# One norm stage in place of four: joining, normalizing, adding x, normalizing again and splitting by groups of four row tiles

### What is the reference?

```python
# L1 (second layer), its end: Y is kept by the kernel as base + za
Y = X + Z
L1 = (Y - Y.mean(-1)) * rsqrt(Y.var(-1) + 1e-5) * gamma + beta
x = x + L1                                   # x_from/X below is x before this sum
h = jnp.maximum(_layernorm(x, axis=-1), 0.0)
# L2: adj = dinv * ((A + A.T)/2 + eye) * dinv; y = (A @ adj) @ h
x = x + L2(h)
h = jnp.maximum(_layernorm(x, axis=-1), 0.0)
# L3: the weight is normalized by its mean and standard deviation and rounded to levels
w_norm = (weight - mean(weight)) / std(weight, ddof=1)
weight_q = _weight_quant(w_norm, wgt_alpha, 3)
x = x + L3(h, weight_q)
```

### Which lines change?

One stage `norms` takes the place of `add_normed` and `norm_scale_split`. It goes through the 16 tiles by four groups of four: in step s VectorE joins group s and takes its statistics, norms group s-1 (two fused operations for each tile) and takes its second statistics, folds the scales of group s-2 and makes the low parts of group s-3. GpSimd adds beta to x ahead of that, ScalarE takes roots and makes the ReLU and the high parts. The sum stays in SBUF in `y`, so its store, `reload` and the DRAM tensor `x2` are gone; the parts lie in the room of X, and the output of the row spreading in that of `term`. The weights are quantized in `spread_rows`: VectorE's first half of it ahead of the low part of tile 0, its second half ahead of that of tile 8, and ScalarE's root ahead of tile 2.

```diff
@@ -1065,54 +1065,57 @@
-def spread_rows(nc, sem, tag, dims, A_T, hi, lo, out_hi, out_lo, row_scale, add_self=None):
-
-
-
+def spread_rows(nc, sem, tag, dims, A_T, hi, lo, out_hi, out_lo, row_scale, quantized):
     N, D, NT = dims
     with Memory(nc) as m:
         o32 = m.sb(f"o32{tag}", [P, 2, D])
         o_ps = [m.ps(f"o_ps{tag}{i}", [P, D]) for i in range(2)]
         mm, o_ready, hi_done, lo_done = (sem(f"{n}{tag}") for n in ("sr_mm", "sr_ready", "sr_hi", "sr_lo"))
+        load, pool_part, act_part, dve_parts = quantize_weights(nc, sem, m, *quantized)
         block = m.block()
+
+        @block.sync
+        def _(sp):
+            load(sp)
+
+        @block.gpsimd
+        def _(pool):
+            pool_part(pool)
         @block.tensor
         def _(pe):
-            for i in range(NT // 2):
-                for b in range(2):
-                    t = 2 * i + b
-                    pe.wait_ge(o_ready, t + 1)
-                    for k in range(NT):
-                        for s, part in enumerate((hi, lo)):
-                            last = nc.tensor.matmul(o_ps[b][:], A_T(k, t), part[:, k, :], start=(k == 0 and s == 0),
-                                                    stop=(add_self is None and k == NT - 1 and s == 1))
-                    if add_self is not None:
-                        for s, part in enumerate((hi, lo)):
-                            last = nc.tensor.matmul(o_ps[b][:], add_self[:], part[:, t, :], start=False, stop=(s == 1))
-                    last.then_inc(mm, 1)
+            for t in range(NT):
+                pe.wait_ge(o_ready, t + 1)
+                for k in range(NT):
+                    for s, part in enumerate((hi, lo)):
+                        last = nc.tensor.matmul(o_ps[t % 2][:], A_T(k, t), part[:, k, :], start=(k == 0 and s == 0),
+                                                stop=(k == NT - 1 and s == 1))
+                last.then_inc(mm, 1)
         @block.scalar
         def _(act):
             act.sem_inc(o_ready, 2)
-            act.sem_inc(hi_done, 2)
-            with act.Fori(0, NT // 2) as i:
-                for b in range(2):
-                    t = 2 * i + b
-                    act.wait_ge(mm, t + 1)
-                    act.wait_ge(lo_done, t + 1)
-                    nc.scalar.activation(o32[:, b], o_ps[b][:], ACT.Copy, scale=row_scale[:, bass.ds(t, 1)]).then_inc(o_ready, 1)
-                    act.wait_ge(o_ready, t + 3)
-                    nc.scalar.activation(out_hi[:, t, :], o32[:, b], ACT.Copy).then_inc(hi_done, 1)
+            for t in range(NT):
+                b = t % 2
+                if t == 2:
+                    act_part(act)
+                act.wait_ge(mm, t + 1)
+                if t >= 2:
+                    act.wait_ge(lo_done, t - 1)
+                nc.scalar.activation(o32[:, b], o_ps[b][:], ACT.Copy, scale=row_scale[:, t:t + 1]).then_inc(o_ready, 1)
+                act.wait_ge(o_ready, t + 3)
+                nc.scalar.activation(out_hi[:, t, :], o32[:, b], ACT.Copy).then_inc(hi_done, 1)
         @block.vector
         def _(dve):
-            dve.sem_inc(lo_done, 2)
-            with dve.Fori(0, NT // 2) as i:
-                for b in range(2):
-                    t = 2 * i + b
-                    dve.wait_ge(hi_done, t + 3)
-                    nc.vector.tensor_tensor(out_lo[:, t, :], o32[:, b], out_hi[:, t, :], ALU.subtract).then_inc(lo_done, 1)
+            moments, levels = dve_parts(dve)
+            moments()
+            for t in range(NT):
+                if t == NT // 2:
+                    levels()
+                dve.wait_ge(hi_done, t + 1)
+                nc.vector.tensor_tensor(out_lo[:, t, :], o32[:, t % 2], out_hi[:, t, :], ALU.subtract).then_inc(lo_done, 1)
...
@@ -2309,16 +2312,6 @@
-def reload(nc, sem, tag, to, source):
-
-    got = sem(f"reloaded{tag}")
-    with nc.Block() as block:
-        @block.sync
-        def _(sp):
-            sp.dma_start(to[:], source.rearrange("(t p) d -> p t d", p=P)).then_inc(got, 16)
-            sp.wait_ge(got, 16)
-
-
@@ -2330,13 +2323,14 @@
     mean, std, c = m.sb("w_mean", [P, 1]), m.sb("w_std", [P, 1]), m.sb("w_col", [P, 8])
     w3_in, w_part, w_total, own_sem, w_root, w_rooted = (sem(n) for n in (
         "w3_in", "w_part_ready", "w_total_ready", "w_own", "w_var", "w_rooted"))
+    scalars_in = sem("scalars_in")
     names = ("L3_gnn_adj_scaling_factor", "L3_gnn_wgt_alpha", "L3_gnn_act_alpha", "L3_gnn_act_alpha2")
     def load(sp):
         sp.dma_start(w[:].rearrange("p (c n) -> p c n", c=DT), W.rearrange("(c p) n -> p c n", p=P)).then_inc(w3_in, 16)
         with nc.allow_non_contiguous_dma(reason="four scalars to all partitions"):
             for k, n in enumerate(names):
-                sp.dma_start(scal[:, k:k + 1], ins[n].rearrange("(o n) -> o n", o=1).to_broadcast([P, 1])).then_inc(w3_in, 16)
+                sp.dma_start(scal[:, k:k + 1], ins[n].rearrange("(o n) -> o n", o=1).to_broadcast([P, 1])).then_inc(scalars_in, 16)
     def pool_part(pool):
         for k in range(2):
...
-    def dve_part(dve):
+    def dve_parts(dve):
...
@@ -2355,111 +2349,182 @@
...
+        def moments():
+            dve.wait_ge(w3_in, 16)
+            v.tensor_reduce(part[:], w[:], AX.X, ALU.add).then_inc(w_part, 1)
+            dve.wait_ge(w_total, 1)
+            do(v.tensor_scalar(mean[:], total[:], -1.0 / COUNT, None, ALU.mult))
+            do(v.tensor_scalar(w[:], w[:], mean[:, 0:1], None, ALU.add))
+            do(v.tensor_tensor(sq[:], w[:], w[:], ALU.mult))
+            v.tensor_reduce(part[:], sq[:], AX.X, ALU.add).then_inc(w_part, 1)
+            dve.wait_ge(w_total, 2)
+            v.tensor_scalar(std[:], total[:], 1.0 / (COUNT - 1), None, ALU.mult).then_inc(w_root, 1)
+        def levels():
+            dve.wait_ge(w_rooted, 1)
+            dve.wait_ge(scalars_in, 16 * 4)
+            do(v.reciprocal(c[:, 2:3], c[:, 1:2]))
+            do(v.tensor_tensor(c[:, 3:4], c[:, 2:3], c[:, 2:3], ALU.mult))
...
+        return moments, levels
+    return load, pool_part, act_part, dve_parts
...
-def add_normed(nc, sem, dims, y, terms, x_from, x_to, gamma, beta, also, quantized):
...
+def norms(nc, sem, dims, y, term, X, x32, sources, gamma, beta, also, row_scale):
+    (N, D, NT), CH = dims, 4
+    NCH = NT // CH
+    halves = X[:].bitcast(F16)
+    hi, lo = halves[:, :, 0:D], halves[:, :, D:2 * D]
     with Memory(nc) as m:
         gam, bet = m.sb("gam", [P, D]), m.sb("bet", [P, D])
+        stats = m.sb("n_stats", [P, NT, 6])
+        mv = [m.sb(f"n_mv{k}", [P, NT, 2]) for k in range(2)]
+        var, rstd = ([m.sb(f"n_{n}{k}", [P, NT]) for k in range(2)] for n in ("var", "rstd"))
+        tmp, scale_all, bias_all = (m.sb(n, [P, NT]) for n in ("n_tmp", "n_scale", "n_bias"))
+        g_in, own_sem, shifted, folded, h_ready, hi_done, lo_done, also_in = (sem(n) for n in (
+            "g_in", "n_own", "n_shifted", "n_folded", "n_h", "n_hi", "n_lo", "also_in"))
+        var_ready, rooted = ([sem(f"n_{n}{k}") for k in range(2)] for n in ("var", "rooted"))
+        x_in, y_in = ([sem(f"n_{n}_in{c}") for c in range(NCH)] for n in "xy")
         block = m.block()
+        group = lambda a, c: a[:, CH * c:CH * c + CH]
+        tiles = lambda c: range(CH * c, CH * c + CH)
         @block.sync
         def _(sp):
+            sp.dma_start(bet[:], row(beta)).then_inc(g_in, 16)
             sp.dma_start(gam[:], row(gamma)).then_inc(g_in, 16)
+            for c in range(NCH):
+                for to, source, got in zip((y, term, X), sources, (y_in, y_in, x_in)):
+                    sp.dma_start(group(to, c), source.rearrange("(k t p) d -> k p t d", t=CH, p=P)[c]).then_inc(got[c], 16)
             sp.dma_start(also[0][:], also[1]).then_inc(also_in, 16)
             sp.wait_ge(also_in, 16)
+        @block.gpsimd
+        def _(pool):
+            pool.wait_ge(g_in, 32)
+            for c in range(NCH):
+                pool.wait_ge(x_in[c], 16)
+                for t in tiles(c):
+                    nc.gpsimd.tensor_tensor(X[:, t, :], X[:, t, :], bet[:], ALU.add).then_inc(shifted, 1)
         @block.scalar
         def _(act):
+            def root(k, c):
+                act.wait_ge(var_ready[k], c + 1)
+                nc.scalar.activation(group(rstd[k], c), group(var[k], c), ACT.Sqrt).then_inc(rooted[k], 1)
+            def split(c):
+                act.wait_ge(folded, 2 * c + 2)
+                if c >= 2:
+                    act.wait_ge(lo_done, CH * (c - 1))
+                for t in tiles(c):
+                    nc.scalar.activation(x32[:, t % (2 * CH)], y[:, t, :], ACT.Relu, bias=bias_all[:, t:t + 1],
+                                         scale=scale_all[:, t:t + 1]).then_inc(h_ready, 1)
+                for t in tiles(c):
+                    act.wait_ge(h_ready, t + 1)
+                    nc.scalar.activation(hi[:, t, :], x32[:, t % (2 * CH)], ACT.Copy).then_inc(hi_done, 1)
+            root(0, 0)
+            for c in range(NCH + 1):
```

(198 more changed lines are left out.)

### What does the profiler show before the change?

The page is one execution under the profiler, slowest core; times in us unless marked ns, Lnnn a source line. Parts: engine busy times, 40 slices in busy tenths (PEclk is TensorE's granted clock), DMA queues, the critical chain, the costliest instruction groups (busy, mean ns, idle before and its releaser), DMA issues. The chain is left out here.

```text
span 2885.7 us, 34713 instructions
## 1 busy us (share of the span) xinstructions
PE 1920.2 (67%) x12099; PEld 1165.3 (40%) x12112; DVE 1741.8 (60%) x4003; ACT 1167.6 (40%) x1420; POOL 140.2 (5%) x154
## 2 busy tenths in 40 slices
PE   2968888874726889885799861827354420397948
PEld 1658787772313344442344441514132210143413
DVE  4558998975557788730211299999999444300052
ACT  1559888873532344432322242717162401310030
POOL 0000000000000211101000000000000006000000
PEclk9989999986968999988899985968777665698958
DMA  5610101003033000001321211100000043001001
GB/s 183 239 38 23 26 22 40 22 11 121 22 115 131 26 19 23 21 17 40 122 95 37 59 17 35 17 10 16 10 10 15 8 161 134 26 0 59 1 0 59
DMA packets 94861, 146.37 MB, mean 51 GB/s; under 512 B 28936, under 2 KB 58504, under 8 KB 91016
## 3 DMA queue, kind: packets, MB, share of 16 engines
q1 hardware_dynamic: 83056, 130.65, 13.5%
q0 software_dynamic: 7232, 12.59, 2.1%
q10 hardware_dynamic: 4448, 1.57, 0.2%
HBM read 89.61 MB, written 55.18 MB: 50 GB/s over the span
## 5 line engine op out<-in xcount | busy, mean ns | idle before, releaser
L569 PE MATMUL acc<-VB,A 128*128 x2048 | 382.2, 256 | 86.9 <-DVE off L536 82.6
L569 PE MATMUL acc<-VB,off 128*128 x2048 | 380.3, 257 | 0.0
L1260 PE MATMUL xo_ps_s<-xs,yT_hi_s 128*128 128x512 f16 x1024 | 315.4, 391 | 7.3 <-ACT xo_s L1335 5.2
L450 ACT ACTIVATE step<-A,d_step 128x1024 bf16<-128x1024 f32 x256 | 275.5, 1180 | 44.7 <-DVE A L534 43.6
L1251 PE MATMUL ytr_s<-id_s,y_hi_s 128*128 128x128 f16 x512 | 46.0, 261 | 317.0 <-ACT y_hi_s L1319 317.0
L569 PEld LDWEIGHTS acc<-VB,A 128*128 128x128 bf16 x2048 | 208.5, 102 | 107.6 <-issue 58.6
L1088 PE MATMUL o_ps_l<-g_hi,M 128*128 128x512 f16 x256 | 98.7, 386 | 166.3 <-ACTq L1097 166.3
L569 PEld LDWEIGHTS acc<-VB,off 128*128 128x128 bf16 x2048 | 205.3, 100 | 3.2
L1260 PE MATMUL xo_ps_s<-xs,yT_lo_s 128*128 128x512 f16 x512 | 198.9, 388 | 0.0
L1536 DVE SCALAR_TENSOR_TENSOR work_s<-AT,mid_i_s 128x2048 f16<-128x2048 f32 x84 | 192.9, 2346 | 0.0
L534 DVE TENSOR_TENSOR A<-step,AT 128x2048 bf16<-128x2048 bf16 x128 | 155.8, 1218 | 41.0 <-ACT step L450 41.0
(11 more groups left out here) (396 smaller groups left out, 3705.7 us busy)
## 6 DMA issues: line engine op xcount, KB each, us to landing
adj_rows<-in_adj SPq DMA_DIRECT2D x16, 1024.0 KB, 5.5
adj<-adj_rows SPq DMA_DIRECT2D x16, 512.0 KB, 2.9
A<-s_rows SPq DMA_DIRECT2D x8, 1024.0 KB, 6.9
sym_rows<-adj SPq DMA_DIRECT2D x16, 512.0 KB, 4.5
enc<-num SPq DMA_DIRECT2D x16, 260.0 KB, 4.5
enc_in<-enc SPq DMA_DIRECT2D x16, 260.0 KB, 2.6
A<-in_x SPq DMA_DIRECT2D x1, 4096.0 KB, 16.2
xs<-in_x SPq DMA_DIRECT2D x1, 4096.0 KB, 16.2
```

What stands on the lines that cost most here:

```text
L450: nc.scalar.activation(step[:, k % 2, e, :], s_bc[:, b, half * HALF:(half + 1) * HALF], ACT.Sigmoid, bias=keep["d_step"][:, bass.ds(h * NT ...
L569: return nc.tensor.matmul(acc[j][:, g, :], (on, off)[g][:, (2 * i + k) % SLOTS, e, bass.ts(j, P)], VB[:, h % 2, 4 * i + 2 * k + e, g].rear ...
L1260: last = nc.tensor.matmul(o_ps[:], a[:, k, :], x[:, k, :], start=(k == 0 and s == 0), stop=(k == NT - 1 and s == 2))
```

### How long did it take before?

| what | value |
|---|---|
| time, median of 3 (lowest, highest) | 2890.21 us (2886.86, 2896.32) |
| the profiled execution: its time, its span | 2887.47 us, 2885.7 us |
| mean granted TensorE clock | 0.839 of full speed |
| busy in the span: PE, DVE, ACT, POOL | 1920.2, 1741.8, 1167.6, 140.2 us |
| last sharpening matmul ends | in the slice 2330 to 2334 us |
| DMA engines busy with the loads of `add_normed` from | about 2338 us (share 0.15 in 2334 to 2338, 0.73 in 2338 to 2342) |
| first matmul of `spread_rows` | in the slice 2496 to 2500 us |
| last matmul of `spread_rows` | in the slice 2610 to 2614 us |
| first matmul of the next `spread_into` | in the slice 2630 to 2634 us |

### What did the forecast say?

Serial chains leave TensorE idle in two gaps around the row spreading; after the change VectorE sets the first gap's pace. Sum: 2890 - 50 - 13 + 1 = 2828 us, range 2814 to 2846.

### Faster or slower?

New time over old: 0.9725, so faster.

The changed kernel takes 2812.99 us (2811.17 to 2814.90, four executions), the kernel before 2891.74 us (2886.86 to 2896.32, four executions: the three behind the 2890.21 us given ahead, and one more of 2893.26). The ratio is 0.9725, with a 95% interval of 0.9713 to 0.9738: 2.75% or about 79 us faster. The two profiled executions have spans of 2885.7 and 2810.9 us, 74.8 us apart.

What follows compares the result with a forecast made beforehand.

Steps and rivals of the forecast that it cites:

- the first gap: TensorE's idle time ahead of the row spreading: 6 + 10 + 66 + 16 + 10 + 8 = 116 us, 50 less.
- the second gap: TensorE's idle time between row spreading and next stage: keeps drain and stage end, about 5 us, loses the reload, 13 less.
- the price of VectorE's large operations: In the norm stage: 16 joins, 32 statistics, 32 fused operations and 16 low parts, 0.68 to 0.69 us each, 66 us.
- Small operations and waits: VectorE's 32 aggregates and some 60 small operations, 16 us; group borders, drain and stage end, 8 us.
- The start: Head of the first gap: 6 us of stage end, then first group's terms, gamma and beta landing some 10 us later.
- Contention with GpSimd: In the norm stage: GpSimd's additions slow 15 VectorE operations from 0.69 to 1.56 us; 10 of 13 us added.
- The quantization in the row spreading: Weight quantization fits under row-spreading tiles of about 7 us with two buffers, and costs 0 to 3 us.
- The way in which it would have been slower: All 96 large VectorE operations pay 0.87 us contention and quantizing stalls the spreading by 15 us: 2916 us; chance 0.015.

### Why was the prediction right in its direction and too cautious in its size?

The prediction was 2828 us, in a range of 2814 to 2846; the kernel takes 2813 us, 1 us below the range. It forecast 62 us less, and the measured difference is 79 us.

**What made the kernel faster.** TensorE stands still ahead of the row spreading while loads, VectorE, ScalarE and GpSimd work one behind the other on both norms. This gap went from 166.3 to 107.9 us, and the gap behind the row spreading from 18.5 to 3.6 us, which is 73.3 of the 74.8 us between the two profiled spans. The 58.4 us of the first gap were taken apart by kernels that undo one part after the other, with one trace for each, so that a step is sure to about 2 us:

| kernel | gap ahead of the row spreading | what the step is worth |
|---|---|---|
| before | 166.3 us | |
| two old stages, but sum on chip and weights quantized in the row spreading | 145.3 us | 21.0 us |
| one stage in phases, first norm still through GpSimd | 123.9 us | 21.4 us |
| the same with two fused VectorE operations instead | 110.3 us | 13.6 us |
| groups interleaved: the changed kernel | 107.9 us | 2.4 us |

So the main cause is that one stage, in which VectorE is busy for 80.34 of 87.30 us, took the place of two stages in series in which the engines waited for one another: 37.4 of the 58.4 us. Of its steps, the 13.6 us for GpSimd's and ScalarE's passes of the first norm stand on a run. The 21.4 us are a bundle: by the two traces, joining the stages (no stage's end, and statistics in VectorE's waits) is 12.5 us of it, GpSimd's passes 8.5 us, of which 7.1 are its later start (there its passes are a loop, here they are unrolled), and the split through more buffers 3.8 us, less 3.3 us for later loads. The weights and the store are the other 21.0 us; the wait between the two stages fell from 15.1 to 3.5 us when the store was gone. The dropped reload is the second gap: with store and reload put back in the changed kernel, that gap was 18.4 us and the first one 106.0 us. The interleaving by groups of four tiles, which the change is built around, is worth only 2.4 us, or 3.3 us when both gaps are counted from VectorE's first join.

**The step that failed most: the price of VectorE's large operations.** They were forecast at 66 us and fill about 60. The prediction took 96 of them at their mean record of 0.68 to 0.69 us, 66 us. That mean is the length of a record, not the distance from one to the next. The same row of the kernel before had both: 16 joins, busy for 9.7 us, mean 685 ns, where 9.7/16 is 0.61 us. Back to back, the records overlap. In the kernel without GpSimd's additions these 96 operations were busy for 61.6 us. As what follows a group of four also begins some 0.09 us before the group's last record ends, they fill about 60 us of the path (an estimate: 61.6 less 24 times 0.09, at most). So about 6 us of the miss are here. VectorE's timeline of the changed kernel shows a group of four statistics in 2.47 us, not 2.72:

```profile
2355.37 2.47 DVE L2471 BATCH_NORM_STATS2 n_stats<-y 128x6 f32<-128x512 f32 x4
```

The Trainium skill, in "VectorE: DVE Perf Modes", section "Two Vector instructions with no wait between them", says that a VectorE instruction waits for all earlier ones to finish only when it is held, by rules on the partitions of its operands; others may start before. The trace agrees, with 0.60 us from start to start for records of 0.68 ((2.47 - 0.68) / 3), on tiles that lie in all 128 partitions.

**Small operations and waits** were taken as 16 and 8 us. In the trace they are about 13 us (3.3 us for each group: 0.5 for each of two aggregations, 1.0 for the first root's correction, 1.3 for the fold) and 6 us (2.8 for the second group, 2.2 behind ScalarE's last split, 1.2 for the end of the stage). The start was forecast too short, which hid a part of the miss: VectorE's first join came 19.5 us behind the last matmul, not 16, as the loads took 14.5 us from their first issue and not 10. Term by term the first gap was forecast at 16 + 66 + 16 + 10 + 8 = 116 us and was about 19.5 + 60 + 13 + 9 + 6, measured as 107.9; this is 8 of the 13 us by which the forecast of the profiled difference missed.

**Contention with GpSimd: right in mechanism and in size, not in place.** The prediction added 10 us, all on large operations that pay 0.87 us each, for GpSimd's additions; the run without them shows about 9, of which 6 lie on eight large operations and 3 on three small ones. GpSimd's and VectorE's timelines of the changed kernel:

```profile
2371.98 6.31 POOL L2430 TENSOR_TENSOR n_x<-n_x,bet 128x512 f32<-128x512 f32 x4 [3.21 <-DMA n_x<-x]
2380.09 5.89 POOL L2430 TENSOR_TENSOR n_x<-n_x,bet 128x512 f32<-128x512 f32 x4 [1.80 <-DMA n_x<-x]
```

```profile
2372.07 6.76 DVE L2503 SCALAR_TENSOR_TENSOR y<-n_term,n_rstd,n_x 128x512 f32<-128x512 f32 x4
2378.75 2.46 DVE L2471 BATCH_NORM_STATS2 n_stats<-y 128x6 f32<-128x512 f32 x4
...
2382.51 4.62 DVE L2490 TENSOR_TENSOR y<-y,n_term 128x512 f32<-128x512 f32 x4
2387.05 2.46 DVE L2471 BATCH_NORM_STATS2 n_stats<-y 128x6 f32<-128x512 f32 x4
...
2393.56 2.73 DVE L2503 SCALAR_TENSOR_TENSOR y<-n_term,n_rstd,n_x 128x512 f32<-128x512 f32 x4
```

Four fused operations take 6.76 us while GpSimd adds and 2.73 us afterwards; four joins take 4.62 in place of 2.50 us. The Trainium skill, in "SBUF — State Buffer", section "SBUF: two separate sides", says that a VectorE operation with two SBUF inputs and a GpSimd one take an exclusive lock on a shared pair of ports, while DMA has ports of its own. By that rule the additions must be the cause and the loads can't be, and the run without the additions agrees: 2.73 us for the four fused operations, with the loads unchanged. The contention also tells why interleaving gained so little. With the same operations in phases (all joins and their statistics, then all first norms, and so on), the additions lay beside statistics, which keep 2.46 us for four beside GpSimd, and in VectorE's waits for the loads. Interleaved, VectorE had two-input work there and was held: it waited for loads and for ScalarE for 5 us in place of 15, but paid 9 us of contention in place of 2.

**The second gap** was forecast to lose 13 us and lost 14.9: what stays is 3.6 us, not 5. **The quantization in the row spreading** was allowed 1 us and costs nothing that shows: the row spreading lasts 112.7 us with it and 113.3 before. Another 1.5 us of the profiled difference lie outside both gaps. The last 4 us of the miss are no step of the sum: the profiled executions are 74.8 us apart and the medians 79, as the profiled execution of before, at 2887.5 us, lies 4 us below its median.

**The way in which it would have been slower**, contention for all 96 operations and a stall in the row spreading, did not come: GpSimd adds in only 22.05 us of the stage, and TensorE's only wait at the row spreading is the one ahead of it.

What stays open: the parts of the 21.4 us of one stage in place of two are placed by reading two traces, and not by a run for each. Whether the 7.1 us of GpSimd's late start could be had without joining the stages is not shown either; no kernel had two stages and unrolled passes.

### What carries over to other kernels?

To price a chain of operations on one engine, divide a row's busy time by its count; the mean of one record also holds what overlaps with the next. Where the other engines stand still behind a serial chain, look first for a second stage whose statistics can fill the first one's waits, then for an engine that passes each tile twice, and only then for an order of groups: here these were worth about 12.5 (read from two traces), 13.6 and 2.4 us. Work put on GpSimd beside a full VectorE is not free (about 9 us for 22 us of additions here, but 2 us where they fell in VectorE's waits or beside its statistics).

### What did the runs show of the hardware that was not expected?

- GpSimd's first operation of a hardware loop, waiting for ScalarE, began 7.1 us after ScalarE's first tile had ended in the kernel before (2388.85 to 2395.97) and 7.3 us in the kernel with two stages; unrolled it began 0.2 us after. In the two slow cases ScalarE's tiles are a loop too, and GpSimd counts up a semaphore behind each wait, so which of these it is, and why, is not shown.
- A store of 4 MB to DRAM costs nothing when its last quarter is issued 12 us ahead of the stage's end, and was part of a wait of 15.1 us when it stood behind a load of M issued 10 us ahead of the stage's last addition; without the store that wait was 3.5 us.
- Small VectorE operations are held by GpSimd as well: one of 0.17 us on 4 elements per partition took 1.29 us while GpSimd added, and in the kernel without the additions all eight of its kind took 0.17 us in the mean.
